# GpSimd instead of VectorE multiplies the dispatch's column tables by the choice

**Profile.** One profiled execution on the slowest core, in us unless ns is written; L12 is line 12 of the kernel. 1 busy time (PEld: TensorE's weight loads), 2 busy tenths in 40 slices (PEclk: granted clock), 3 DMA queues, 4 the chain that ended last, 5 costly groups with the idle time before them and its releaser, 6 DMA issues.

```text
span 371.4 us, 6259 instructions
## 1 busy us (share of the span) xinstructions
PE 315.1 (85%) x1582; PEld 253.2 (68%) x1582; DVE 250.7 (67%) x804; ACT 166.6 (45%) x426; POOL 170.9 (46%) x205
## 2 busy tenths in 40 slices
PE   6898988889998999999899999457699785999920
PEld 5686767767777888887688687245578653887810
DVE  4899784679645556555378787638948788576625
ACT  3645544553055666665443334541267611565300
POOL 4356763200377655447777656603104104746540
PEclk9999999899699999999899999959979969899985
DMA  7998001099948222213322225698591101321237
GB/s 223 410 424 348 1 8 51 0 327 308 275 126 279 90 75 89 79 45 110 103 100 101 86 84 163 239 354 366 223 339 61 57 2 44 112 73 71 87 105 304
DMA packets 24529, 58.90 MB, mean 159 GB/s; under 512 B 3120, under 2 KB 16560, under 8 KB 23216
## 3 DMA queue, kind: packets, MB, share of 16 engines
q1 hardware_dynamic: 18352, 41.73, 31.4%
q0 software_dynamic: 6144, 16.79, 13.5%
HBM read 38.58 MB, written 11.53 MB: 135 GB/s over the span
## 4 chain that ended last, share of the span: by engine, by line
PE 54%; DVE 19%; POOL 7%; issue 6%; DMA 5%; ACT 5%; ACTq 1%; DVEq 0%; POOLq 0%; SPq 0%
PE ps L1773 21%; PE ps L1788 10%; PE ps L1764 3%; POOL ye_dram L620 3%; PE ps L1781 3%; DVE act L983 3%; PE ps L1634 2%; DMA y_in<-ye_dram 2%; PE ps L1834 2%; DVE prod L941 2%; PE ps L1739 2%; POOL act_lo L591 2%; PE ps L1851 2%; DVE stats L916 2%; PE ps L1550 2%
## 5 line engine op out<-in xcount | busy, mean ns | idle before, releaser
L1773 PE MATMUL ps<-wx,xs 128*128 x408 | 108.2, 388 | 3.7 <-ACT xs L801 2.3
L613 POOL DMA_INDIRECT xg<-hn_dram,row_from x64 | 61.2, 956 | 71.3 <-DVE row_from L1134 25.9
L1773 PEld LDWEIGHTS ps<-wx,xs 128*128 128x128 f32 x408 | 73.7, 194 | 13.7 <-issue 6.0
L620 POOL DMA_INDIRECT ye_dram<-y_pack,row_to x64 | 62.7, 979 | 39.5 <-DVE y_pack L1267 28.8
L1788 PE MATMUL ps<-wx,actT_e 128*128 x204 | 62.4, 389 | 0.0
L1246 DVE COPY actT_e<-ps 128x128 f32<-128x128 f32 x102 | 29.6, 290 | 43.2 <-PE ps L1781 42.6
L1267 DVE SCALAR_TENSOR_TENSOR y_pack<-ps,in_item,y_pack 128x256 f32 x102 | 49.3, 483 | 13.4 <-issue 7.6
L801 ACT ACTIVATE xs<-xgT 128x256 f32 x102 | 42.2, 414 | 13.7 <-issue 3.9
L793 ACT ACTIVATE xgT<-ps 128x256 f32<-128x256 f32 x64 | 24.5, 383 | 47.9 <-PE ps L1764 47.6
L809 ACT ACTIVATE sil_e<-ps 128x128 f32<-128x128 f32 x102 | 28.2, 276 | 38.5 <-PE ps L1773 38.2
L1788 PEld LDWEIGHTS ps<-wx,actT_e 128*128 128x128 f32 x204 | 31.0, 192 | 8.3 <-issue 1.1
(11 more groups left out here) (223 smaller groups left out, 549.7 us busy)
## 6 DMA issues: line engine op xcount, KB each, us to landing
wx<-wx_dram SPq DMA_DIRECT2D x10, 1536.0 KB, 12.5
y_in<-ye_dram SPq DMA_DIRECT2D x8, 768.0 KB, 9.1
y_pack<-zeros SPq DMA_DIRECT2D x1, 3584.0 KB, 15.6
hn_dram<-hn SPq DMA_DIRECT2D x4, 512.0 KB, 2.6
y_pack<-zeros SPq DMA_DIRECT2D x1, 2048.0 KB, 11.9
y_in<-ye_dram SPq DMA_DIRECT2D x4, 512.0 KB, 5.0
y_pack<-zeros SPq DMA_DIRECT2D x1, 1536.0 KB, 7.2
w_raw<-w_dram SPq DMA_DIRECT2D x3, 384.0 KB, 7.8
```

Source lines behind the costliest of these rows:

```text
L613: pool.indirect_dma_start(out=xg[:, n % NG, :], out_offset=None, in_=hn_dram, in_offset=bass.IndirectOffsetOnAxis(ap=g.row_from[:, c:c + 1 ...
L620: pool.indirect_dma_start(out=g.rows, out_offset=bass.IndirectOffsetOnAxis(ap=g.row_to[:, c:c + 1], axis=0), in_=g.y_pack[:, D * c:D * c + ...
L1773: mm = pe.matmul(ps[:, 2 + n % 2, 0:2 * P], xs[:, n % 2, P * c:P * c + P], g.wx[:, bass.ds(at + 2 * P * c, 2 * P)], start=(c == 0), stop=( ...
```

**Timings so far.**

- median of 3 runs: 373.27 us (371.01 to 374.48)
- profiled execution: 373.18 us, span 371.4 us
- TensorE busy: 315.1 us (85%)
- VectorE busy: 250.7 us (67%)
- ScalarE busy: 166.6 us (45%)
- GpSimd busy: 170.9 us (46%)
- granted TensorE clock, mean: 0.929

**Reference program.**

```python
def _L0_ffn_ref(x, gate_w, w11, w33, w22, sw1, sw2, sw3):
    xf = x.reshape(-1, DIM)
    w, idx = _gate(xf, gate_w)          # 6 of 32 experts for each token
    c = jnp.zeros((T, E), xf.dtype).at[jnp.arange(T)[:, None], idx].add(w)
    g = jnp.einsum('td,eid->tei', xf, w11)
    u = jnp.einsum('td,eid->tei', xf, w33)
    act = jax.nn.silu(g) * u
    y = jnp.einsum('tei,te,edi->td', act, c, w22)
    shared = jax.nn.silu(xf @ sw1.T) * (xf @ sw3.T) @ sw2.T
    return (y + shared).reshape(x.shape)
x = x + _L0_ffn_ref(_layernorm(x, axis=-1), ...)
```

**Change tried.** GpSimd makes the product of at_col and the choice (picks), once at_col of the part is there, in the time between its last work for the norms and its first gather. VectorE makes only at_col and at_row. A new semaphore, pick_step, tells TensorE that the product is there, and VectorE that at_col may be overwritten. The counts on code_step go from three to two for a part.

```diff
--- before.py
+++ after.py
@@ -384,6 +384,7 @@
         wx_loaded = sem("wx_loaded")
         sel_done, count_done, cnt_done, rank_done = (sem(n) for n in ("sel", "count", "cnt", "rank"))
         slot_step, code_step, code_q_done = sem("slot_step"), sem("code_step"), sem("code_q")
+        pick_step = sem("pick_step")
         table_done, rows_done = sem("table"), sem("rows_done")
 
         item_sums, place_step = sem("item_sums"), sem("place_step")
@@ -432,7 +433,7 @@
         SUM_BANK = [2, 3, 5, 7]
 
 
-        CODES_DONE, ROWS_DONE, OFFS = 3 * len(TABLES), 2, 4
+        CODES_DONE, ROWS_DONE, OFFS = 2 * len(TABLES), 2, 4
         TABLES1 = [(0, 4), (4, 8)]
         STEPS1 = 2 * TH + 1
 
@@ -605,6 +606,18 @@
             inverse_std(1, 2)
             inverse_std(1, 3)
 
+            def picks(n):
+
+                t0, t1 = TABLES[n]
+                place, cols = slice(t0 % TH, t0 % TH + t1 - t0), [P, t1 - t0, PACKS, K0]
+                pool.wait_ge(code_step, 2 * n + 1)
+                pool.tensor_tensor(col_code[:, t0:t1, 1, :, :], at_col[:, place, :, :],
+                                   pick_b[:, t0:t1, :].unsqueeze(2).to_broadcast(cols), ALU.mult).then_inc(pick_step, 1)
+
+            pool.wait_ge(tables_ready, 13)
+            for n in range(len(TABLES)):
+                picks(n)
+
             def gather(g, c):
 
                 n = g.pack0 + c
@@ -774,7 +787,7 @@
             def code_q(n):
 
                 t0, t1 = TABLES[n]
-                a.wait_ge(code_step, 3 * n + 1)
+                a.wait_ge(code_step, 2 * n + 1)
                 a.activation(col_code[:, t0:t1, 0, :, :], at_col[:, t0 % TH:t0 % TH + t1 - t0, :, :], ACT.Copy,
                              scale=own_code[:, 0:1]).then_inc(code_q_done, 1)
 
@@ -1110,14 +1123,11 @@
                     v.wait_ge(slot_step, SLOTS)
                 else:
                     v.wait_ge(code_q_done, 1)
-                    v.wait_ge(code_step, 3)
+                    v.wait_ge(pick_step, 1)
                 v.tensor_tensor(at_col[:, place, :, :], iota_k[:, 0:PACKS, :].unsqueeze(1).to_broadcast(cols),
                                 slot_d[:, t0:t1, :].unsqueeze(2).to_broadcast(cols), ALU.is_equal).then_inc(code_step, 1)
                 v.tensor_tensor(at_row[:, t0:t1, :, :], iota_k[:, 1:P + 1, :].unsqueeze(1).to_broadcast(rows),
                                 slot_m[:, t0:t1, :].unsqueeze(2).to_broadcast(rows), ALU.is_equal).then_inc(code_step, 1)
-                v.wait_ge(code_step, 3 * n + 1)
-                v.tensor_tensor(col_code[:, t0:t1, 1, :, :], at_col[:, place, :, :],
-                                pick_b[:, t0:t1, :].unsqueeze(2).to_broadcast(cols), ALU.mult).then_inc(code_step, 1)
 
             def table_rows():
 
@@ -1733,7 +1743,8 @@
 
                 t0, t1 = TABLES[n]
                 pe.wait_ge(code_q_done, n + 1)
-                pe.wait_ge(code_step, 3 * n + 3)
+                pe.wait_ge(code_step, 2 * n + 2)
+                pe.wait_ge(pick_step, n + 1)
                 for t in range(t0, t1):
                     for k in range(K0):
                         mm = pe.matmul(ps[:, 2, 256:256 + 2 * PACKS].rearrange("p (a c) -> p a c", a=2),
```

**Effect.** Change in run time: +0.84%.

The changed kernel takes 375.56 us (372.24 to 378.43, 22 runs) against 373.12 us (369.13 to 375.01, 22 runs) before, a ratio of 1.0084 with a 95% interval of 1.006 to 1.0109. At 373.1 us that is 3.1 us more, between 2.2 and 4.1; the ratio is taken over the fast runs of both kernels, and the medians of all runs lie 2.4 us apart. The profiled execution took 375.66 us, with a span of 373.9 us.

What follows compares the result with a forecast made beforehand. The prediction took a serial chain of VectorE's tables, TensorE's table products and the shared down product to bound the kernel. Tables 3 us late, less 0.3 us from the clock, made +2.7 us: 376.0 us, range 372.8 to 378.6.

Steps and rivals of the forecast that it cites:

- GpSimd would be slower and would end later than VectorE had: First choice product: started no earlier than at_row, GpSimd ends at 89.9 us even wholly beside it, 0.5 us late.
- TensorE could start 0.7 us sooner if GpSimd were in time: First table: VectorE's saving would let TensorE start 0.7 us sooner, but GpSimd was not expected to be done by then.
- The two engines hold each other up: Beside at_row: GpSimd would run only after it, from 88.75 to 91.5 us, starting the first table products 2.0 us late.
- counter-case: Strongest opposite case: GpSimd undisturbed beside the row table, 0.5 us late; full clock for the down product gives 1.1 us: 372.7 us.
- The sign of it: Kernel before: two GpSimd subtractions beside a VectorE one with two inputs in SBUF took 3.43 us, not 2.5.
- The size of the delay: End of the tables: last table product near 99.3 us, 3 us late, all on the path to gathers and down product.
- GpSimd's work as 2.8 and 2.1 us: GpSimd's choice products of 1152 and 864 elements, estimated at about 2.3 ns an element behind a fixed part.
- The second wait of TensorE: Before the second part: TensorE, done with the first at 95.0 us, idles about a microsecond for GpSimd, ending near 96 us.
- 0.3 us from a down product at full clock: Shared down product: starting later, it may run at full clock instead of 0.50; gain put at 0.3 us.
- the prediction's sum: Whole kernel: last table product 3 us late, less 0.3 us from the clock, gives +2.7 us.

**Why the prediction was right, and which of its terms were off.**

VectorE's first table instruction makes at_col, the table of pack numbers, and its second at_row, the table of rows. Behind them comes the product of at_col and the choice, which the change moves from VectorE to GpSimd, and then TensorE's products over the tables. As the traces begin the tables at different times, times are compared behind the start of the first at_col where this is said; the others are those of one trace as it stands.

**The outcome.** The kernel takes 3.1 us more (2.2 to 4.1). The main cause is that TensorE's products over the dispatch tables end 2.33 us later (12.38 us behind the start of at_col, not 10.05), because GpSimd's products of the column tables end later than VectorE's did, and the gathers and the shared experts' down product come straight behind them. When VectorE alone made a delay of 2.48 us at the same place, with GpSimd out of the tables, the kernel took 4.6 us more (2.4 to 6.8), or about 2.0 us more when its two runs at a granted clock of 0.933 are set against five of the kernel before at 0.932 or 0.933. With half the delay, 1.17 us, the kernel took 1.2 us more (0 to 2.4). So late table products alone bring a loss of this size; whether all 3.1 us are theirs is not shown.

**Nothing was freed by taking 1.63 us off VectorE.** The prediction said that GpSimd would be slower and would end later than VectorE had. It did: for the first part the product of 1152 elements ended 4.49 us behind the start of at_col (89.35 - 84.86), and VectorE's had ended at 3.10 us (88.65 + 0.75 - 86.30). Next to nothing of it was hidden beside at_row: GpSimd started 0.23 us behind at_row and took 3.58 us, which is 0.14 us earlier than if it had begun its 2.20 us only when at_row was done. The prediction also said that TensorE could start 0.7 us sooner if GpSimd were in time. That was read too high: in the trace of the kernel before, TensorE was at work on the first 8 of its down products until 89.12 us and waited only 0.43 us for VectorE, so 0.43 us was the most to be won.

**The two engines hold each other up.** This was the step that separated the forecast from its counter-case, in which GpSimd runs undisturbed and is only 0.5 us late. The sign of it was in the trace of the kernel before: two GpSimd subtractions took 3.43 us and not 2.5, and the VectorE instruction beside them (w_lo, two inputs in SBUF) took 1.79 us, where the fastest of its kind took 0.69 us. In the changed kernel GpSimd's product of 1152 elements took 3.58 us. With at_row made ahead of at_col, so that GpSimd began when at_row was done, the same 1152 elements took 2.20 us. The difference of 1.38 us is about the 1.52 us for which at_row and the product overlapped in the changed kernel (85.77 to 87.29 us). The hold-up works both ways: a VectorE instruction with two inputs in SBUF that took 0.28 us took 2.20 us beside a GpSimd product, and a 32x4 one (fill) took 1.98 us, not 0.16, and ended with GpSimd's product. The Trainium skill, page "SBUF — State Buffer", section "Who interferes with whom", states that a VectorE instruction with two SBUF inputs contends with a GpSimd instruction that reads SBUF, over ports that are locked by one of them, and that the order of issue decides who waits. The trace agrees for these pairs: at_row first, and GpSimd waited; GpSimd first, and VectorE's 0.28 us instruction waited.

The order of issue does not account for GpSimd's second product, of 864 elements, which took 3.46 us in the changed kernel. It was issued at 90.28 us there, beside at_row of the second part. VectorE's two table instructions of the third part were issued behind it, at 91.40 and 91.61 us, and yet ran in their usual 0.29 and 0.54 us, up to 92.15 us. GpSimd's product ended 1.59 us after that, at 93.74 us, about as long as 864 elements take at the pace of the next paragraph. So it stood still behind three VectorE instructions in a row. When only the second and third part were on GpSimd, the same was seen (3.39 us, 1.58 us of them behind the last of the three). Why GpSimd did not come in between stays open: with at_row made first, a VectorE table instruction of 288 elements issued 0.30 us behind GpSimd's did wait, and took 1.83 us.

**The size of the delay, the term that was mis-sized.** The prediction put the last table product 3 us late; it was 2.33 us. It had taken GpSimd's work as 2.8 and 2.1 us, from the 2.3 ns an element of a subtraction in f32. On bf16, 1152 elements took 2.20 us and 288 took 0.66 us, so (2.20 - 0.66) / 864 = 1.8 ns an element. The first table product was therefore 1.4 us late and not 2.0. The second wait of TensorE, put at about a microsecond, was 0.89 us. It is a loss of its own: with only the second and third part on GpSimd, the first table product was on time, TensorE waited 1.13 us ahead of the second part, and the last table product ended 1.17 us late.

**The clock gave nothing back.** The prediction hoped for 0.3 us from a down product at full clock. The opposite came: it took 6.34 us and not 5.91. Before, the clock was at 0.50 (1.2 GHz) for 6.8 us and came back 2.7 us after the down product had begun; two traces of the kernel before agree on that within 0.1 us. In the changed kernel it was at 0.50 for 10.2 us and came back 3.6 us after the down product had begun. The low stretch did not move back with the work. It began at the same place, 7.0 us behind the start of at_col and 7.2 us before, and ended 3.2 us later, while the down product began only 2.3 us later. The table products do not feel it: 24 of them took 3.36 us at full clock and 3.36 us at 0.50; the down product does. So the first item's product started 2.63 us later than before (21.32 us behind the start of at_col, not 18.69), and the prediction's sum was 2.7 us. That the two agree so well is luck, as two errors cancelled: 0.7 us too much for the tables (3.0, not 2.33), 0.6 us too little for the down product and the clock (-0.3, not +0.3).

**What stays open.** From the first item to the end of the span, 267.7 us passed in the changed kernel and 266.4 and 266.5 us in the two traces of the kernel before. But it was 264.3 us with the delay made by VectorE and 265.4 us with two parts on GpSimd, so single traces can't place the last half microsecond of the 3.1. Nor is it settled what makes the clock fall, and why it stayed low longer in the changed kernel. With TensorE's first wait for GpSimd filled by 7 products that nothing reads, it fell as in the changed kernel, 7.3 us behind the start of at_col, and stayed low for 10.2 us. With twice as many fillers, which also moved the tables back by 1.6 us, it stayed full until 14.6 us and was low for 3.4 us, and the kernel was slower, 377.75 us.

**What to carry to other kernels.**

Work that is moved to a second engine to run beside the first gains only if the two can run together: look in the trace of the kernel before for places where they overlap, and see whether either takes longer there. Here the trace of the kernel before had one such place (3.43 us for two GpSimd instructions that take 2.5 us alone). In the changed kernel a VectorE instruction with two inputs in SBUF and a GpSimd one ran one after the other, and the moved product was three times as slow by itself (2.20 against 0.75 us). Where the next engine already waits for the work, as TensorE did here for 0.43 us, all of the slower engine's extra time is paid, and no more than that wait can be won.

**What the runs showed of the hardware that I had not expected.**

- GpSimd's product of two bf16 tiles runs at 1.8 ns an element for 128 partitions (0.66 us for 288, 2.20 us for 1152), faster than its f32 subtraction of 512 elements (1.27 us at the least). The Trainium skill, "GPSIMD Engine Reference", section "Elementwise — side-by-side cycle accounting", has 4497 ns for an f32 addition of 2048 elements; by that figure I estimate 2.2 ns an element. The f32 subtraction, 2.5 ns an element with its fixed part, lies near it; for this bf16 product the measured 1.8 ns decides.
- GpSimd's product of 864 elements, issued beside one VectorE instruction with two inputs in SBUF, stood still through that one and two more that were issued behind it (3.46 us in the changed kernel, 3.39 us with two parts on GpSimd, 1.59 and 1.58 us of them behind the last of the three). What decides whether GpSimd gets in between isn't shown.
- A tensor_scalar of VectorE with 4 elements in each of 32 partitions, f32 from SBUF to SBUF, stood still for 1.8 us beside GpSimd's product, though it reads a single tile; one that read PSUM just ahead of it (fill_a) took 0.14 us. A comparison (begun, 32x80), with one tile in SBUF and one value from PSUM, took 0.76 us in the changed kernel, where it ended with GpSimd's second product, and 0.25 us before.
- The stretch at clock 0.50 was 6.8 us in both traces of the kernel before, 10.2 us in the changed kernel and in three variants (row table first, two parts on GpSimd, short fill), 10.0 us with VectorE's delay, and 3.4 us with the long fill. The clock fell 7.0 to 7.8 us behind the start of at_col in all but the last, whether TensorE had waited 1.8 us ahead of the tables, as in the changed kernel, or 0.3 us, as with the short fill.
